# Transformer layer on 8 cores: the weight sums of the feed-forward matrices in another order among the attention steps

## The diff under test

A function `weight_ops` now says what is done with which piece in which step. Gate and up sums run at 1.25 a step, in steps 0 to 51; their mean is made at step 54; their roundings run at 16 in 17 steps from step 56. The 32 down sums run at 4 in 7 steps from step 56 as well, in the same four slots, and have a mean of their own at step 118. Of the gate and up sums a quarter stay on VectorE (16), of the down sums every second is put there (16), so VectorE has 32 instead of 24 and ScalarE 64 instead of 72. ScalarE's sum writes its |w| over the piece in f32 rather than to a bf16 tile `junk`. TensorE waits only for VectorE's reading of the mean's bank, not for the whole sequence.

```diff
-P2_0 = 52
+MEAN_GU = 54
+P2_0 = 56
+MEAN_DN = 118
...
+def weight_ops(s):
+
+    out = [("p1", k) for k in range(5 * s // 4, 5 * (s + 1) // 4) if 0 <= k < NGU]
+    n = s - P2_0
+    out += [("p2", k) for k in range(16 * n // 17, 16 * (n + 1) // 17) if 0 <= k < NGU]
+    out += [("p1", NGU + k) for k in range(4 * n // 7, 4 * (n + 1) // 7) if 0 <= k < NCH - NGU]
+    return out
+
+
+def p1_on_dve(k):
+    return k % 4 == 0 if k < NGU else k % 2 == 0
...
+def wop_done(n):
+
+    kind, k = WOPS[n]
+    if kind == "p2":
+        return "a_p2", k + 1
+    if p1_on_dve(k):
+        return "v_p1", P1_DVE.index(k) + 1
+    return "a_p1", P1_ACT.index(k) + 1
...
     def s_chunk(e, n):
-        k = n % NCH
+        k = WOPS[n][1]
         if n >= 4:
-            m = n - 4
-            if m >= NCH:
-                e.wait_ge(sm["a_p2"], m - NCH + 1)
-            elif m % 4 == 0:
-                e.wait_ge(sm["v_p1"], m // 4 + 1)
-            else:
-                e.wait_ge(sm["a_p1"], m // 4 * 3 + m % 4)
+            nm, count = wop_done(n - 4)
+            e.wait_ge(sm[nm], count)
...
-                if s < NCH // 2:
-                    s_chunk(e, n)
-                    s_chunk(e, n + 1)
-                    n += 2
-                else:
-                    for k in p2_chunks(s - 2):
-                        if n < NCH + NGU:
-                            s_chunk(e, n)
-                            n += 1
+                for op in weight_ops(s if s < P2_0 else s - 1):
+                    if n < len(WOPS):
+                        s_chunk(e, n)
+                        n += 1
...
-    def t_mean(e):
-        e.wait_ge(sm["v_p1"], NCH // 4)
-        e.wait_ge(sm["a_p1"], NCH // 4 * 3)
-        e.wait_ge(sm["v_nrm"], NCH // 2 + 2 - 3)
-        e.matmul(pf(3, 0, NCH), A("ones32"), A("acc"), start=True, stop=True).then_inc(
+    def t_mean(e, s, lo, hi, dve, act):
+        e.wait_ge(sm["v_p1"], dve)
+        e.wait_ge(sm["a_p1"], act)
+        e.wait_ge(sm["v_nrm"], s - 3)
+        e.matmul(pf(3, lo, hi), A("ones32"), A("acc")[:, lo:hi], start=True, stop=True).then_inc(
             sm["t_mean"], 1)
-        e.wait_ge(sm["v_mean"], 1)
+        e.wait_ge(sm["v_msum"], 1 if lo == 0 else 2)
...
-                if 0 <= s < NCH // 2 and s % 2 == 0:
-                    v_p1(e, 2 * s)
+                for kind, k in weight_ops(s):
+                    if kind == "p1" and p1_on_dve(k):
+                        v_p1(e, k)
...
-        e.activation(A("junk"), A("slab")[:, (k % 4) * 1024:(k % 4 + 1) * 1024], AF.Abs,
+        w = A("slab")[:, (n % 4) * 1024:(n % 4 + 1) * 1024]
+        e.activation(w, w, AF.Abs,
                      accum_out=A("acc")[:, k:k + 1]).then_inc(sm["a_p1"], 1)
...
-                if 0 <= s < NCH // 2:
-                    for k in (2 * s, 2 * s + 1):
-                        if k % 4 != 0:
-                            a_p1(e, k)
-                for k in p2_chunks(s - 1):
-                    a_p2(e, k)
-                for k in p2_chunks(s - 2):
-                    a_tape(e, k)
+                for kind, k in weight_ops(s):
+                    if kind == "p1" and not p1_on_dve(k):
+                        a_p1(e, k)
+                for kind, k in weight_ops(s - 1):
+                    if kind == "p2":
+                        a_p2(e, k)
+                for kind, k in weight_ops(s - 2):
+                    if kind == "p2":
+                        a_tape(e, k)
```

More of the change, by code:

```diff
@@ L119, in down_chunk @@
     return ()
[L122 to L126, removed]
+def weight_ops(s):
[6 more added lines that the diff above has]
+    return k % 4 == 0 if k < NGU else k % 2 == 0
+WOPS = [op for s in range(NS) for op in weight_ops(s)]
+WOP_AT = {op: n for n, op in enumerate(WOPS)}
+P1_DVE = [k for kind, k in WOPS if kind == "p1" and p1_on_dve(k)]
+P1_ACT = [k for kind, k in WOPS if kind == "p1" and not p1_on_dve(k)]
+P1_DVE_GU = len([k for k in P1_DVE if k < NGU])
+P1_ACT_GU = len([k for k in P1_ACT if k < NGU])
+assert len(WOPS) == NCH + NGU
+def wop_done(n):
[5 more added lines that the diff above has]
+    return "a_p1", P1_ACT.index(k) + 1
 def build_consts():
@@ L216 @@
     "c_in stg0 stg1 stg2 stg3 v_cast w_rout w_o w_gl w_gr xb_ld res_ld0 res_ld1 y1_st0 y1_st1 "
-    "v_setup ch0 ch1 ch2 ch3 v_p1 a_p1 t_mean v_mean g_p2 a_p2 tw0 tw1 tw2 tw3 "
+    "v_setup ch0 ch1 ch2 ch3 v_p1 a_p1 t_mean v_msum v_mean g_p2 a_p2 tw0 tw1 tw2 tw3 "
     "t_x a_x t_q a_q t_k v_k t_v v_v t_rq v_rq v_pool t_rkv v_rkv "
@@ L283, in build_program @@
         assert where[under] == where[name], (under, name)
-    sb["junk"] = nc.alloc_sbuf_tensor_at("junk", [128, 1024], BF16, offset=where["slab8"])
     sb["stage"] = nc.alloc_sbuf_tensor_at("stage", [128, 8192], F32, offset=where["P"])
@@ L399, in sync_attention @@
                         s_y1(e, 1, t)
-        assert n == NCH + NGU
+        assert n == len(WOPS)
     def ring_slot(n):
@@ L702, in tensor_attention @@
                     t_trans(e, s - 2)
-                if s == NCH // 2 + 2:
-                    t_mean(e)
+                if s == MEAN_GU:
+                    t_mean(e, s, 0, NGU, P1_DVE_GU, P1_ACT_GU)
+                if s == MEAN_DN:
+                    t_mean(e, s, NGU, NCH, len(P1_DVE), len(P1_ACT))
                 if 0 <= s - 3 < NS:
@@ L1094, in v_p1, with v_mean_gu @@
     def v_p1(e, k):
-        e.wait_ge(sm["ch%d" % (k % 4)], (k // 4 + 1) * 16)
-        e.tensor_reduce(A("acc")[:, k:k + 1], A("slab")[:, (k % 4) * 1024:(k % 4 + 1) * 1024], AX.X,
+        n = WOP_AT["p1", k]
+        e.wait_ge(sm["ch%d" % (n % 4)], (n // 4 + 1) * 16)
+        e.tensor_reduce(A("acc")[:, k:k + 1], A("slab")[:, (n % 4) * 1024:(n % 4 + 1) * 1024], AX.X,
                         ALU.add, apply_absolute_value=True).then_inc(sm["v_p1"], 1)
-    def v_mean(e):
+    def v_mean_gu(e):
         m = A("mcols")
         e.wait_ge(sm["t_mean"], 1)
-        e.reduce_sum(A("msum")[:, 0:2], pf(3, 0, 64).rearrange("p (n t) -> p t n", t=2), AX.X)
-        e.reduce_sum(A("msum")[:, 2:3], pf(3, 64, 96), AX.X)
+        e.reduce_sum(A("msum")[:, 0:2], pf(3, 0, NGU).rearrange("p (n t) -> p t n", t=2),
+                     AX.X).then_inc(sm["v_msum"], 1)
         e.drain()
-        e.tensor_scalar(A("msum")[:, 0:3], A("msum")[:, 0:3], 1.0 / (4096 * 1024), 1e-5, ALU.mult,
+        e.tensor_scalar(A("msum")[:, 0:2], A("msum")[:, 0:2], 1.0 / (4096 * 1024), 1e-5, ALU.mult,
                         ALU.max)
@@ L1110, in v_mean, with v_mean_dn @@
         e.tensor_copy(m[:, 0:2], A("msum")[:, 0:2])
-        e.reciprocal(m[:, 4:7], A("msum")[:, 0:3])
+        e.reciprocal(m[:, 4:6], A("msum")[:, 0:2])
+        e.drain()
+        e.tensor_scalar(m[:, 2:3], m[:, 5:6], 1e-5, None, ALU.mult)
+        e.drain().then_inc(sm["v_mean"], 1)
+    def v_mean_dn(e):
+        m = A("mcols")
+        e.wait_ge(sm["t_mean"], 2)
+        e.reduce_sum(A("msum")[:, 2:3], pf(3, NGU, NCH), AX.X).then_inc(
+            sm["v_msum"], 1)
+        e.drain()
+        e.tensor_scalar(A("msum")[:, 2:3], A("msum")[:, 2:3], 1.0 / (4096 * 1024), 1e-5, ALU.mult,
+                        ALU.max)
+        e.drain()
+        e.reciprocal(m[:, 6:7], A("msum")[:, 2:3])
         e.tensor_tensor(m[:, 3:4], A("msum")[:, 1:2], A("msum")[:, 2:3], ALU.mult)
         e.drain()
-        e.tensor_scalar(m[:, 2:3], m[:, 5:6], 1e-5, None, ALU.mult)
         e.tensor_scalar(m[:, 3:4], m[:, 3:4], 1.0 / 127.0, None, ALU.mult)
@@ L1128, in vector_attention @@
                     v_max(e, s)
-                if s == NCH // 2 + 2:
-                    v_mean(e)
+                if s == MEAN_GU:
+                    v_mean_gu(e)
+                if s == MEAN_DN:
+                    v_mean_dn(e)
                 if 0 <= s - 3 < NS:
@@ L1507, in a_p1 @@
     def a_p1(e, k):
[L1508 to L1511, removed]
-        e.activation(A("junk"), A("slab")[:, (k % 4) * 1024:(k % 4 + 1) * 1024], AF.Abs,
+        n = WOP_AT["p1", k]
+        e.wait_ge(sm["ch%d" % (n % 4)], (n // 4 + 1) * 16)
+        if P1_ACT.index(k) >= 1:
+            e.wait_ge(sm["a_p1"], P1_ACT.index(k))
+        w = A("slab")[:, (n % 4) * 1024:(n % 4 + 1) * 1024]
+        e.activation(w, w, AF.Abs,
                      accum_out=A("acc")[:, k:k + 1]).then_inc(sm["a_p1"], 1)
     def a_p2(e, k):
+        n = WOP_AT["p2", k]
         e.wait_ge(sm["g_p2"], k + 1)
@@ L1519, in a_p2 @@
         e.activation(A("slab8")[:, (k % 4) * 1024:(k % 4 + 1) * 1024],
-                     A("slab")[:, (k % 4) * 1024:(k % 4 + 1) * 1024], AF.Sign,
+                     A("slab")[:, (n % 4) * 1024:(n % 4 + 1) * 1024], AF.Sign,
                      bias=A("cols")[:, 2:3], saturate=False).then_inc(sm["a_p2"], 1)
@@ L1677, in g_p2 @@
     def g_p2(e, k):
[L1679 to L1682, removed]
+        n = WOP_AT["p2", k]
+        mcol = 4 + k % 2
+        w = A("slab")[:, (n % 4) * 1024:(n % 4 + 1) * 1024]
+        e.wait_ge(sm["ch%d" % (n % 4)], (n // 4 + 1) * 16)
```

(7 more changed lines are left out.)

## What the kernel has to compute

```python
def _weight_quant(w):
    scale = 1.0 / jnp.clip(jnp.mean(jnp.abs(w)), 1e-05)
    wq = jnp.clip(jnp.round(w * scale), -1.0, 1.0) / scale
    return w + jax.lax.stop_gradient(wq - w)

def _bitlinear(x, w):
    return jnp.einsum('bsi,oi->bso', _act_quant(x), _weight_quant(w))

gate = jax.nn.silu(_bitlinear(x, w_gate))
up = _bitlinear(x, w_up)
return _bitlinear(gate * up, w_down)

x = _layernorm(x + attention(x))
x = _layernorm(x + feed_forward(x))
```

## The kernel as it stood

| what | before |
|---|---|
| median of 3 runs | 2344.26 us |
| the profiled execution, its own time | 2341.87 us |
| its span, slowest core | 2340.3 us |
| spans of the cores | 2327.6 to 2340.3 us |
| busy PE, DVE, ACT, POOL | 91%, 72%, 33%, 20% |
| chain that ended last: PE, DVE, its queue, DMA, ACT | 72%, 9%, 6%, 4%, 2% |
| first and last score maximum of attention start at | 75.0 and 899.4 us |
| first and last sum of a piece on VectorE start at | 78.2 and 382.8 us |
| first and last rounding on GpSimd start at | 428.2 and 874.4 us |

### Its profile

One profiled execution on the slowest core, in us unless ns is written; L12 is line 12 of the kernel. 1 busy time (PEld: TensorE's weight loads), 2 busy tenths in 40 slices (PEclk: granted clock), 3 DMA queues, 4 the chain that ended last, 5 costly groups with the idle time before them and its releaser, 6 DMA issues.

```text
span 2340.3 us, 42515 instructions; the slowest of 8 cores (2327.6 to 2340.3 us)
## 1 busy us (share of the span) xinstructions
PE 2135.9 (91%) x13474; PEld 1142.4 (49%) x13474; DVE 1678.6 (72%) x2862; ACT 763.5 (33%) x1474; POOL 457.6 (20%) x576
## 2 busy tenths in 40 slices
PE   4788898998999967898999999999999999999997
PEld 3455565665666633343444444444444444444443
DVE  3688777788887886566975865866857857818764
ACT  1476666566666543143201201201201202201100
POOL 0033323454544453032000000000000000000001
PEclk9899999999999987999999999999999999999998
DMA  9867676354555463477352342342333332322323
GB/s 280 216 200 216 204 212 199 102 145 129 148 152 163 154 201 102 142 252 229 106 180 90 136 144 90 132 157 99 140 121 126 127 110 99 135 73 90 126 73 108
DMA packets 91686, 345.77 MB, mean 148 GB/s; under 512 B 10704, under 2 KB 23376, under 8 KB 77136
## 3 DMA queue, kind: packets, MB, share of 16 engines
q1 hardware_dynamic: 58896, 269.05, 34.9%
q10 hardware_dynamic: 27648, 62.93, 7.5%
q0 software_dynamic: 4928, 11.08, 3.2%
HBM read 291.18 MB, written 62.91 MB: 151 GB/s over the span
## 4 chain that ended last, share of the span: by engine, by line
PE 72%; DVE 9%; DVEq 6%; issue 5%; DMA 4%; ACT 2%; POOL 1%; ACTq 1%; SPq 0%; POOLq 0%
PE ps L822 31%; PE ps L874 19%; PE ps L503 7%; PE ps L678 4%; DMA slab<-tff 2%; PE ps L514 2%; DVE pm L1327 2%; DVEq L1065 1%; DVE d L1063 1%; PE ps L525 1%; DVEq L941 1%; PE ps L653 1%; PE ps L580 1%; PE ps L563 1%; PE ps L598 1%
## 5 line engine op out<-in xcount | busy, mean ns | idle before, releaser
L822 PE MATMUL ps<-xqT,ring 128*128 128x512 bf16 x4096 | 901.6, 381 | 20.4 <-DVE inner L1294 9.8
L822 PEld LDWEIGHTS ps<-xqT,ring 128*128 128x128 fp8e4 x4096 | 400.3, 98 | 506.3 <-issue 39.4
L1625 ACT ACTIVATE sg<-ps,mcols 128x512 f32<-128x512 f32 x256 | 175.9, 687 | 1031.7 <-PE ps L822 958.1
L874 PE MATMUL ps<-ring,q 128*128 128x512 fp8e4 x2048 | 445.4, 379 | 1.6 <-ACT xqT L1584 1.6
L1294 DVE TENSOR_TENSOR inner<-sg,ps 128x512 f32<-128x512 f32 x256 | 175.2, 684 | 199.8 <-PE ps L822 176.0
L874 PEld LDWEIGHTS ps<-ring,q 128*128 128x128 bf16 x2048 | 200.0, 98 | 241.4 <-issue 4.3
L1327 DVE TENSOR_REDUCE pm<-inner 128x512 f32<-128x2048 f32 x56 | 206.4, 3686 | 2.4 <-DVE inner L1294 2.4
L1462 ACT ACTIVATE P<-ps,nmax 128x128 bf16<-128x128 f32 x512 | 146.5, 375 | 188.0 <-DVE nmax L942 187.4
L1265 DVE TENSOR_TENSOR qt<-inner,sxbc 128x512 f32<-128x512 f32 x256 | 175.1, 684 | 4.1 <-DVE q L1278 0.5
L1278 DVE TENSOR_SCALAR q<-qt 128x512 bf16<-128x512 f32 x256 | 107.6, 421 | 89.4 <-PE ps L874 89.3
L1739 POOL TENSOR_TENSOR ors<-omv,cols 128x1 f32<-128x1 f32 x32 | 13.1, 410 | 790.7 <-DVE omv L1385 790.7
(11 more groups left out here) (153 smaller groups left out, 2517.8 us busy)
## 6 DMA issues: line engine op xcount, KB each, us to landing
ring<-tape SPq DMA_DIRECT2D x96, 1024.0 KB, 4.9
slab<-tff SPq DMA_DIRECT2D x160, 512.0 KB, 5.3
res<-xin SPq DMA_DIRECT2D x32, 512.0 KB, 5.4
y1d<-res SPq DMA_DIRECT2D x32, 512.0 KB, 5.9
ys<-y1d SPq DMA_DIRECT2D x32, 512.0 KB, 8.2
y1nd<-ys ACTq DMA_DIRECT2D x32, 512.0 KB, 2.9
dslab<-tff ACTq DMA_DIRECT2D x32, 512.0 KB, 6.2
yb<-y1nd SPq DMA_DIRECT2D x32, 512.0 KB, 7.7
```

What stands on the lines that cost most here:

```text
L822: mm = e.matmul(pf(bs + og % 4), seg[:, ((og % 8) * 8 + k) * 128:((og % 8) * 8 + k + 1) * 128], xqT(i)[:, k * 512:(k + 1) * 512], start=(k ...
L874: mm = e.matmul(pf(bk + t), A("q2")[:, kk * 512 + t * 128:kk * 512 + (t + 1) * 128], seg[:, (kk % 16) * 512:(kk % 16 + 1) * 512], start=(k ...
L1625: e.activation(A("sg")[:, (c % 2) * 512:(c % 2 + 1) * 512], pf(bank_s(i) + (2 * c) % 4), AF.Silu, scale=A("mcols")[:, 0:1]).then_inc(sm["a ...
```

## Timing with the edit

Run time went up by 0.78%.

| | before | after |
|---|---|---|
| median | 2344.25 us | 2363.34 us |
| ratio, with its 95% interval | 1 | 1.0078 [1.0058, 1.0098] |
| spans of the cores | 2327.6 to 2340.3 us | 2337.8 to 2361.5 us |
| last score maximum on core 5 starts at | 899.4 us | 922.8 us |
| core 5, busy DVE and ACT in the whole span | 1678.6, 763.5 us | 1689.3, 754.7 us |

The kernel became slower by 0.78%, about 19 us, and the loss is there when attention ends: on core 5 the last score maximum starts 23.4 us later. It had first gained: the score maximum of step 56 starts at 428.0 instead of 444.0 us. In some executions of either kernel the cores of one die run at a lower granted clock and the time is longer; the medians in this document include those executions, the ratios do not.

The account below looks back on a forecast made before the run. It took attention as bound by VectorE's work plus about 1.2 us a step. Early -11 and +2 us and late +19 us net +10 us; against -10 us for waits at the start, that gave 2343 us, range 2325 to 2360.

Parts of the forecast that it names:

- What bounds attention: Attention, about the first 900 us: a step takes VectorE's work plus about 1.2 us, engines running in one chain.
- Early steps, -11 us and +2 us: Fewer sums on VectorE save 0.23 us a step over 48 steps, -11 us; steps 48 to 51 gain sums, +2 us.
- -10 us for the start: Mostly at the start, ScalarE waited 19.7 us for pieces; most goes at 1.25 a step, half counted, -10 us.
- Late sums on VectorE, +19 us: 16 down pieces fall on VectorE inside 56 late steps with the roundings, at 1.209 us each: +19 us.
- The waits for pieces: Late steps, roundings and sums sharing four slots: pieces might land late; kept outside the sum.
- the strongest way to the slow side: Late slot return and 4.8 us loads: if each of 56 late steps lost 0.9 us, 2393 us; no separate chance.
- The in-place write: ScalarE's sum writing over the piece: changes no size that is on the path, nothing counted.

## Looking back

### Why the prediction was wrong

The prediction was 2343 us in a range of 2325 to 2360 us, by a gain in the early steps that a loss in the late steps takes back. The kernel took 2363.34 us. The cause of the slowdown is the 32 down sums among the late steps. Without them and their loads the kernel took 2329.69 us; with them it takes 31 us more, by the ratios. Some 18 us of that are there even when every piece lands in time, and some 13 us are waits for weight pieces that land late; each of the two is uncertain by about 5 us. The rest of the change gains 13 us, which does not pay for both.

The starts of the score maxima, one in each step, show where the time goes on core 5. The numbers are us from the one step's start to the other's.

| steps | before | the change | residual loads later, signs earlier | no down sums | also no second mean's matmul and wait |
|---|---|---|---|---|---|
| 0 to 56 | 369.0 | 352.0 | 351.7 | 351.3 | 351.5 |
| 56 to 112 | 349.9 | 384.8 | 369.0 | 350.1 | 350.1 |
| 112 to 120 | 58.2 | 61.7 | 61.0 | 62.0 | 58.9 |
| 120 to 127 | 47.3 | 48.3 | 47.9 | 48.1 | 48.3 |

From before to the change that is -17.0 + 34.9 + 3.5 + 1.0 = +22.4 us. Of the 34.9 us, 15.8 us went with the waits for pieces, and the other 19.1 us stayed when these were gone.

- **What bounds attention: right where pieces come in time.** The prediction said that a step is VectorE's work plus about 1.2 us. In the early steps after, from 120 to 360 us, it is 240/38 = 6.32 us with 195.93/38 = 5.16 us of VectorE. With the waits for pieces removed (residual loads two steps later, signs a step earlier), from 480 to 720 us, there were 37 steps and VectorE was busy 199.34 us: 6.49 us a step with 5.39 us of VectorE. In the kernel as changed the same stretch has 6.86 us a step with 5.31 us of VectorE, and there the rule breaks, because a step also waits for pieces.
- **Early steps, -11 us and +2 us, and -10 us for the start: right.** The sum is -19 us. To step 56 core 5 gained 17.0 us, and 17.7 us without the down sums. The waits for pieces on core 5 before 430 us did go, from 23.1 us to none; how much of the gain is theirs and how much is VectorE's smaller work was not split.
- **Late sums on VectorE, +19 us: right in size.** With the waits removed and all sums kept, the ratio was 1.0023 against 0.9946 without the sums, 0.77% or 18 us, and steps 56 to 112 on core 5 took 369.0 instead of 350.1 us. With the sums cut to 16 columns and the waits kept, the ratio was 0.66% less than the change's, 15 us. That it is VectorE's part alone, as the prediction counted, is not shown: these numbers hold ScalarE's 16 sums too, and the first holds the loads as well.
- **The waits for pieces: the step that failed.** The prediction put them beside the sum, as the strongest way to the slow side with 0.9 us in each of 56 steps and 2393 us, and counted zero. The mechanism was the one it named, a slot given back a step after the rounding and wanted a step later; the size was between. There were 25 to 46 us of waits on a core, of which 13 us reached the time (ratio 1.0078 with them, 1.0023 when the signs were made a step earlier and the residual loads two steps later). On core 5, the slowest, steps 56 to 112 took 384.8 instead of 369.0 us, 15.8 us or 0.28 us in each of the 56 steps; on the other cores it was 2 to 17 us.
- **What it did not see: SyncE's queue.** Every eighth step SyncE waits for two stores of residual rows to land before it goes on to the next piece. The kernel before had the same wait, 52.4 us in 440 to 880 us, and no piece came late by it: each slot came round only every four and a half steps (four slots, 8 pieces in 9 steps); with 1.5 pieces a step it is every 2.7 steps. Moving the residual loads alone brought 2353.17 us, 0.34% less by the ratios, with intervals that just overlap, so its share is likely but not shown clear of noise. No kernel had the earlier signs alone.
- **The second mean, counted as nothing:** steps 112 to 120 took 3.5 us more on core 5 than before. With the down sums left out it was 3.8 us more, and with the second mean's matmul and TensorE's wait for it left out as well, 0.7 us. So this term is about 3 us.
- **The in-place write:** counted as nothing, and the traces agree: ScalarE's sum took 1057 ns (median) before and 1071 ns after.
- **No trade between the engines:** with all down sums on ScalarE the kernel took 2355.67 us, 0.24% less by the ratios, with intervals that overlap, though VectorE was rid of 19 us of sums. ScalarE's own waits for pieces rose to 44.1 us on core 5.

### What to carry to other kernels

When work is added to the users of a ring of buffers, price the ring. The time until a buffer is wanted again is the number of slots divided by the pieces a step; in it must fit the time until the slot is given back, what the issuing queue may be waiting for, and the landing time. Here it went from 4.5 to 2.7 steps, and 25 to 46 us of waits appeared on every core in the late steps, where there had been 1.2 us at most. When the rows show that such a margin is nearly used up, its cost belongs in the sum and not only beside it. And work moved to another stage brings nothing if that stage is bound by the same engine: the 32 sums, 16 of them on VectorE at 1.21 us each, cost 15 to 18 us in the late steps, apart from the waits for pieces.

### What the runs showed of the hardware

The eight cores run the same program on other data. With the waits for pieces the spans differed by 24 us (2337.8 to 2361.5 us); with the waits taken out they differed by 7 us. The data are hardly the reason: in four executions of the change, one core of each of the pairs 0 and 1, 2 and 3, 4 and 5, 6 and 7 was slower than the other by 6 to 21 us each time, and which one it was changed from execution to execution. It looks as if the two cores of a pair compete for something and one loses; what it is was not tested.

TensorE's granted clock from 480 to 720 us on core 5 was 0.95 in the change, 0.99 in the kernel without waits for pieces and 1.00 before. The sum of the waits alone does not decide it: with only the residual loads moved core 5 still waited 39.0 us for pieces, and the granted clock was 0.99.
